# New order and bank tables for all engines of a two-layer graph network with attention

### What does this kernel compute?

```python
h = relu(layernorm(x))
for l in range(2):                                     # graph layers
    u_left = h @ (h @ W_left[l].T).T / sqrt(384)       # "G", then "U"
    u_right = h @ (h @ W_right[l].T).T / sqrt(384)
    u = u_left * triu(adj, 0) + u_right * triu(adj, 1).T
    e = exp(u) * adj
    att = e / (sum(e) + 1e-10)                         # "E"
    ctx = att @ (h @ W_lin[l].T + b_lin[l])            # "H", then "X"
    h = relu(layer_norm(ctx, ln_a[l], ln_b[l]))        # "X", "N"
x = x + h
c = relu(layernorm(x))                                 # "CL", "CT"
q, k, v = c @ Wq.T, c @ Wk.T, c @ Wv.T + bv            # "QK", "V"; 12 heads of 32
s = q @ k.T / sqrt(384) + 2 * adj                      # "S"
p = softmax(s), rows of zeros give 0                   # "EX", "R", "RS", "SC"
out = x + (p @ v) @ Wo.T + bo                          # "P" (transpose of p), "O", "Y"
```

### What was edited?

All five order tables and the bank table are replaced. Every table keeps its steps, but in another order, and some entries move over the iteration's border, so that their `behind` changes by one: for instance `(3, "S", 7)` of TensorE becomes `(2, "S", 7)`, and `(1, "T", 0, 1)`, the first entry of VectorE, becomes `(0, "T", 0, 1)` near the end. The code is unchanged. Parts of the two longest tables and the bank table are left out.

```diff
 TENSOR_ORDER = (
-    (3, "P", 3), (3, "S", 7), (1, "G", 0, 0), (2, "X", 1, 0), (2, "X", 1, 1), (1, "G", 0, 1), (3, "P", 4),
-    (1, "G", 0, 2), (3, "O", 0), (1, "H", 0, 0), (3, "S", 8), (1, "H", 0, 1), (3, "P", 5), (1, "U", 0, 0),
-    (2, "CT", 0), (3, "S", 9), (2, "CT", 1), (3, "P", 6), (1, "U", 0, 1), (3, "S", 10), (2, "QK", 0), (3, "P", 7),
-    (3, "S", 11), (2, "QK", 1), (1, "X", 0, 0), (3, "P", 8), (1, "X", 0, 1), (3, "O", 1), (2, "V", 0), (3, "P", 9),
-    (3, "P", 10), (1, "T", 1, 0), (3, "P", 11), (1, "T", 1, 1), (2, "V", 1), (3, "O", 2), (1, "G", 1, 0),
-    (2, "S", 0), (3, "Y", 0), (2, "S", 1), (3, "Y", 1), (1, "G", 1, 1), (2, "S", 2), (1, "G", 1, 2), (2, "QK", 2),
-    (2, "S", 3), (1, "H", 1, 0), (2, "P", 0), (1, "H", 1, 1), (2, "S", 4), (2, "S", 5), (1, "U", 1, 0),
-    (1, "U", 1, 1), (0, "T", 0, 0), (0, "T", 0, 1), (2, "S", 6), (2, "P", 1), (2, "P", 2),
+    (2, "X", 1, 0), (2, "X", 1, 1), (1, "G", 0, 1), (3, "O", 0), (1, "G", 0, 2), (3, "P", 4), (1, "H", 0, 0),
+    (3, "P", 5), (1, "H", 0, 1), (3, "S", 8), (1, "U", 0, 0), (2, "CT", 0), (2, "CT", 1), (1, "U", 0, 1),
+    (3, "S", 9), (3, "P", 6), (3, "S", 10), (3, "P", 7), (2, "QK", 0), (3, "S", 11), (2, "QK", 1), (3, "P", 8),
+    (3, "O", 1), (1, "X", 0, 0), (3, "P", 9), (1, "X", 0, 1), (2, "V", 0), (3, "P", 10), (3, "P", 11), (2, "V", 1),
+    (3, "O", 2), (1, "T", 1, 0), (2, "QK", 2), (1, "T", 1, 1), (3, "Y", 0), (2, "S", 0), (3, "Y", 1), (2, "S", 1),
+    (1, "G", 1, 0), (2, "S", 2), (1, "G", 1, 1), (2, "S", 3), (1, "G", 1, 2), (2, "P", 0), (1, "H", 1, 0),
+    (1, "H", 1, 1), (2, "S", 4), (1, "U", 1, 0), (1, "U", 1, 1), (0, "T", 0, 0), (0, "T", 0, 1), (2, "S", 5),
+    (2, "S", 6), (2, "P", 1), (2, "P", 2), (2, "P", 3), (2, "S", 7), (0, "G", 0, 0),
 )
 SCALAR_ORDER = (
-    (2, "E", 1, 1), (3, "EX", 4), (2, "EH", 1, 0), (2, "EH", 1, 1), (3, "EX", 5), (1, "G", 0, 0), (3, "P", 1),
-    (3, "EX", 6), (3, "SC", 4), (3, "P", 2), (3, "P", 3), (3, "SC", 5), (1, "G", 0, 1), (3, "EX", 7), (3, "SC", 6),
-    (3, "P", 4), (1, "G", 0, 2), (3, "P", 5), (1, "HH", 0, 0), (3, "EX", 8), (2, "CT", 0), (2, "CT", 1),
-    (1, "HH", 0, 1), (3, "SC", 7), (1, "E", 0, 0), (3, "O", 0), (3, "EX", 9), (3, "P", 6), (1, "E", 0, 1),
-    (1, "EH", 0, 0), (2, "QK", 0), (3, "SC", 8), (1, "EH", 0, 1), (3, "EX", 10), (3, "P", 7), (3, "EX", 11),
...
-    (0, "T", 0, 1),
+    (3, "P", 1), (3, "P", 2), (3, "P", 3), (1, "G", 0, 0), (3, "EX", 6), (1, "G", 0, 1), (3, "SC", 4), (3, "SC", 5),
+    (3, "O", 0), (3, "EX", 7), (3, "P", 4), (1, "G", 0, 2), (3, "P", 5), (3, "SC", 6), (3, "SC", 7),
+    (1, "HH", 0, 0), (2, "CT", 0), (2, "CT", 1), (1, "HH", 0, 1), (3, "EX", 8), (1, "E", 0, 0), (3, "P", 6),
+    (3, "EX", 9), (3, "SC", 8), (1, "E", 0, 1), (2, "QK", 0), (1, "EH", 0, 0), (3, "P", 7), (1, "EH", 0, 1),
...
+    (1, "EH", 1, 1), (2, "EX", 5),
 )
 VECTOR_ORDER = (
-    (1, "T", 0, 1), (3, "A", 5), (3, "R", 4), (3, "S", 6), (3, "RS", 4), (3, "A", 6), (3, "R", 5), (3, "S", 7),
...
-    (3, "R", 9), (3, "S", 11), (3, "A", 10), (3, "RS", 9), (3, "R", 10), (3, "A", 11), (1, "X", 0, 0),
-    (3, "RS", 10), (3, "R", 11), (1, "X", 0, 1), (3, "RS", 11), (1, "N", 0, 0), (1, "N", 0, 1), (3, "O", 1),
-    (1, "T", 1, 0), (1, "T", 1, 1), (0, "LNXa"), (3, "O", 2), (2, "QK", 1), (2, "V", 0), (2, "S", 0), (2, "V", 1),
-    (2, "S", 1), (3, "Y", 0), (2, "A", 0), (1, "G", 1, 0), (2, "R", 0), (2, "RS", 0), (3, "Y", 1), (2, "A", 1),
-    (2, "S", 2), (1, "G", 1, 1), (2, "A", 2), (0, "LNXb"), (1, "G", 1, 2), (2, "R", 1), (2, "S", 3), (2, "RS", 1),
-    (2, "R", 2), (2, "RS", 2), (1, "H", 1, 0), (2, "A", 3), (2, "QK", 2), (1, "H", 1, 1), (2, "S", 4), (2, "R", 3),
-    (2, "S", 5), (2, "RS", 3), (1, "U", 1, 0), (2, "A", 4), (1, "U", 1, 1), (0, "T", 0, 0),
+    (3, "A", 6), (3, "S", 7), (3, "R", 5), (3, "A", 7), (2, "X", 1, 0), (3, "RS", 5), (2, "X", 1, 1),
...
+    (3, "S", 10), (3, "O", 0), (3, "R", 9), (3, "A", 9), (2, "QK", 0), (3, "RS", 9), (3, "S", 11), (3, "A", 10),
+    (3, "R", 10), (3, "A", 11), (3, "RS", 10), (0, "LNXa"), (3, "R", 11), (3, "RS", 11), (1, "X", 0, 0),
+    (1, "X", 0, 1), (1, "N", 0, 0), (1, "N", 0, 1), (3, "O", 1), (3, "O", 2), (1, "T", 1, 0), (2, "QK", 1),
+    (1, "T", 1, 1), (2, "V", 0), (3, "Y", 0), (2, "S", 0), (0, "LNXb"), (2, "A", 0), (3, "Y", 1), (2, "S", 1),
+    (2, "S", 2), (2, "R", 0), (2, "R", 1), (2, "RS", 0), (2, "A", 1), (2, "V", 1), (2, "S", 3), (2, "RS", 1),
+    (2, "A", 2), (2, "R", 2), (1, "G", 1, 0), (1, "G", 1, 1), (1, "G", 1, 2), (2, "R", 3), (2, "RS", 2),
+    (2, "A", 3), (1, "H", 1, 0), (2, "RS", 3), (2, "QK", 2), (2, "S", 4), (1, "H", 1, 1), (1, "U", 1, 0),
+    (2, "A", 4), (1, "U", 1, 1), (0, "T", 0, 0), (0, "T", 0, 1), (2, "S", 5), (2, "A", 5), (2, "R", 4), (2, "S", 6),
+    (2, "RS", 4),
 )
 GPSIMD_ORDER = (
-    (2, "E", 1, 1), (2, "EL", 1, 0), (2, "EL", 1, 1), (2, "X", 1, 0), (2, "X", 1, 1), (1, "MASK"), (2, "CLp"),
-    (1, "HL", 0, 0), (1, "HL", 0, 1), (1, "E", 0, 0), (1, "E", 0, 1), (1, "EL", 0, 0), (1, "EL", 0, 1),
-    (1, "X", 0, 0), (1, "X", 0, 1), (0, "LNXp"), (2, "ACC"), (1, "HL", 1, 0), (1, "HL", 1, 1), (1, "E", 1, 0),
+    (2, "X", 1, 0), (2, "X", 1, 1), (1, "MASK"), (2, "CLp"), (1, "HL", 0, 0), (1, "HL", 0, 1), (1, "E", 0, 0),
+    (1, "E", 0, 1), (1, "EL", 0, 0), (1, "EL", 0, 1), (1, "X", 0, 0), (1, "X", 0, 1), (0, "LNXp"), (2, "ACC"),
+    (1, "HL", 1, 0), (1, "E", 1, 0), (1, "HL", 1, 1), (1, "E", 1, 1), (1, "EL", 1, 0), (1, "EL", 1, 1),
 )

 SYNC_ORDER = (
-    (0, "ldx"), (1, "ldat"), (2, "stack", 0), (2, "ldac"), (2, "stack", 1), (0, "ldan"), (3, "store"), (1, "ldres"),
-    (2, "stack", 2),
+    (0, "ldx"), (2, "stack", 0), (2, "ldac"), (2, "stack", 1), (3, "store"), (1, "ldres"), (2, "stack", 2),
+    (0, "ldan"), (0, "ldat"),
 )
...
```

### What does the profiler show before the change?

The page is one execution under the profiler, slowest core; times in us unless marked ns, Lnnn a source line. Parts: engine busy times, 40 slices in busy tenths (PEclk is TensorE's granted clock), DMA queues, the critical chain, the costliest instruction groups (busy, mean ns, idle before and its releaser), DMA issues.

```text
span 1875.5 us, 47574 instructions
## 1 busy us (share of the span) xinstructions
PE 1809.4 (96%) x13824; PEld 1715.7 (91%) x13824; DVE 1623.4 (87%) x5334; ACT 1316.3 (70%) x3751; POOL 558.5 (30%) x841
## 2 busy tenths in 40 slices
PE   4899999999999999999999999999999999999976
PEld 4789999999999999999999999999999999999964
DVE  5788889988889998889898888998888999888874
ACT  2267777777777776767777777777777777676766
POOL 1332323332223332232332322333222333223210
PEclk9899999999999999999999999999999999999985
DMA  5177565557656547756556755555765655675543
GB/s 167 50 102 111 84 91 81 91 91 109 97 76 88 91 84 108 109 78 83 85 92 98 109 87 86 81 91 90 109 97 76 89 92 85 106 109 79 77 71 56
DMA packets 149892, 171.52 MB, mean 91 GB/s; under 512 B 9824, under 2 KB 137568, under 8 KB 149856
## 3 DMA queue, kind: packets, MB, share of 16 engines
q1 hardware_dynamic: 149856, 171.09, 58.6%
HBM read 57.80 MB, written 12.58 MB: 38 GB/s over the span
## 4 chain that ended last, share of the span: by engine, by line
PE 92%; DVE 3%; DMA 2%; issue 1%; ACT 1%; SPq 0%; POOL 0%; DVEq 0%; ACTq 0%
PE ps_bank L794 64%; PE ps_bank L920 9%; PE ps_bank L877 7%; PE ps_bank L932 5%; PE ps_bank L910 5%; PE ps_bank L835 2%; DMA qk_stack<-qk_parts 2%; PE ps_bank L884 1%; DMA prob_t<-in_w 1%; SPq L339 0%; ACT prob L536 0%; DVE hT_lo L603 0%; DVE z L631 0%; DVE att L691 0%; DVE stats L610 0%
## 5 line engine op out<-in xcount | busy, mean ns | idle before, releaser
L545 ACT ACTIVATE prob<-prob,row_scale 128x256 f32<-128x256 f32 x768 | 343.8, 502 | 165.3 <-DVE row_scale L759 165.3
L536 ACT ACTIVATE prob<-neg_t,neg_max 128x256 f32<-128x256 f32 x768 | 382.6, 502 | 57.4 <-PE ps_bank L920 34.0
L738 DVE CUSTOM_DVE_ANT_0 neg_t<-ps_bank,adj_c 128x256 f32<-128x256 f32 x768 | 292.6, 418 | 76.3 <-PE ps_bank L910 65.6
L556 ACT ACTIVATE prob_t<-ps_bank 128x512 f32<-128x512 f32 x384 | 225.2, 596 | 98.5 <-PE ps_bank L920 89.2
L746 DVE TENSOR_REDUCE any_t<-neg_t 128x2 f32<-128x512 f32 x384 | 259.0, 675 | 0.0
L920 PE MATMUL ps_bank<-ident,prob 128*128 128x128 f32 x1536 | 220.7, 277 | 6.4 <-ACT prob L545 5.3
L920 PEld LDWEIGHTS ps_bank<-ident,prob 128*128 128x128 f32 x1536 | 183.3, 143 | 14.2 <-issue 4.8
L432 POOL TENSOR_TENSOR acc<-x,b_o 128x384 f32<-128x384 f32 x64 | 63.5, 1015 | 424.8 <-DMA out<-acc 424.8
L496 ACT ACTIVATE g_hi<-ps_bank 128x512 fp32r<-128x512 f32 x192 | 114.2, 595 | 105.9 <-PE ps_bank L794 105.9
L794 PE MATMUL ps_bank<-hT_hi,w_hi_left 128*128 128x256 f32 x576 | 168.5, 293 | 14.0 <-DVE hT_lo L603 14.0
L910 PE MATMUL ps_bank<-qk_stack 128*128 128x256 f32 x768 | 162.1, 300 | 10.1 <-DMA qk_stack<-qk_parts 7.8
(11 more groups left out here) (126 smaller groups left out, 5703.3 us busy)
## 6 DMA issues: line engine op xcount, KB each, us to landing
qk_stack<-qk_parts SPq DMA_DIRECT2D x384, 256.0 KB, 6.7
x_in<-in_x SPq DMA_DIRECT2D x32, 384.0 KB, 7.7
x<-in_x SPq DMA_DIRECT2D x32, 384.0 KB, 3.7
out<-acc SPq DMA_DIRECT2D x32, 384.0 KB, 6.0
adj_n<-in_adj SPq DMA_DIRECT2D x32, 256.0 KB, 8.3
adj_tr<-in_adj_t SPq DMA_DIRECT2D x32, 256.0 KB, 6.6
adj_c<-in_adj SPq DMA_DIRECT2D x32, 256.0 KB, 8.2
prob_t<-in_w SPq DMA_DIRECT2D x30, 192.0 KB, 2.4
```

What stands on the lines that cost most here:

```text
L536: ins = act.activation(prob[:, k % PROB_BUFS, i, :], neg_t[:, k % 2, i, :], ACT.Exp, bias=neg_max[:, col:col + 1], scale=-1.0, accum_out=r ...
L545: ins = act.activation(prob[:, k % PROB_BUFS, i, :], prob[:, k % PROB_BUFS, i, :], ACT.Copy, scale=row_scale[:, col:col + 1])
L556: act.activation(prob_t[:, :, 2 * pr:2 * pr + 2, qb * P:(qb + 1) * P], banks[BANK[step]][:, :].rearrange("p (a b m) -> p a b m", a=NB, b=2 ...
L738: ins = dve.tensor_tensor_reduce(neg_t[:, k % 2, i, :], banks[BANK[step]][:, i * NODES:(i + 1) * NODES], adj_c[:, qb, :], -2.0, BIG, ALU.a ...
```

### What were the times without the change?

| | |
|---|---|
| time, median of 3 runs | 1876.01 us (1873.68 to 1876.18) |
| the profiled execution | 1877.18 us, its span 1875.5 us |
| granted TensorE clock, mean | 0.983 |
| TensorE matmul busy | 1809.4 us (96%) |
| VectorE busy | 1623.4 us (87%) |
| ScalarE busy | 1316.3 us (70%) |
| GpSimd busy | 558.5 us (30%) |
| chain that ended last | PE 92%; DVE 3%; DMA 2%; issue 1%; ACT 1% |

### What did the forecast say?

The prediction took TensorE, busy for all of 176 to 1700 us, to bound the loop, and expected gains only in fill and drain: 1876.0 - 6.6 - 0.5 = 1868.9 us, given as 1869 us, range 1862 to 1880.

### Did it help?

New time over old: 1.111, so slower.

The changed kernel takes 2083.81 us (2082.61 to 2085.31, 4 runs), beside 1874.85 us for the kernel before: 1.111 times as long, 95% interval 1.110 to 1.113. That is 209 us more, and 204 us beyond the upper end of the range.

The account below looks back on a forecast made before the run.

Parts of the forecast that it names:

- this stretch can't shrink: Loop, 176 to 1700 us: TensorE is busy throughout and no matmul changes, so earlier inputs gain nothing; no term in the sum.
- The fill: Start of the kernel: the second hT split no longer waits behind a late weight piece; third g_lo at 26.5 us, 6.6 us less.
- The drain: End of the kernel: SC 7 goes ahead of EX 8 where the clock is 0.50; about 0.5 us less.
- The rival: Loop: late adj_tr load, masks or another hand-over makes TensorE wait 0.5 us in 29 iterations, 14.5 us; 1883.4 us; slower 0.18.

### Why was the prediction wrong?

**The main cause** of the 209 us is not in the order but in where VectorE's loop lies in its stream of instructions: with the same tables and 48 idle instructions (semaphore increments that nobody waits for) ahead of the loop, 202.7 of them were gone. The new tables move some steps over the iteration's border, so 12 more instructions stand ahead of the loop (its first is number 539 instead of 527), and a loop of 298 instructions that stayed resident no longer does. After each of its 27 jumps back five 8 KB packets of code come by DMA: VectorE stands still for 7.2 us, in which two of them come, and the other three come later, while it works. The old tables with twelve idle instructions ahead of the loop took 2132.0 us; the new ones took 1881.1 us with 48 ahead, 1887.7 us with 116, and 2091.0 us with 128. The first and the last of these four show 154 and 155 code packets, as many as the changed kernel, the other two 20 and 21.

The places of these four runs and of the two kernels (bad: 539 and 667; good: 527, 587 and 655) fit one rule, which is a reading of them and not more: the code is held in blocks of 128 instructions, and a loop that touches three of them stays, while one that touches four does not. Where the block borders lie follows only from the outcomes.

The Trainium skill, "Runtime: NRT & Kernel Launch", section "Instruction fetch mechanics", says that a taken branch whose target is outside the current window forces a DMA fetch of the target page before execution goes on. The trace agrees, with 7.2 us at each jump. The section gives blocks of 16 KiB, 256 instructions, and a window of two; here the packets of the queue whose count follows VectorE's loop have 8 KB, and 539 and 667 are both bad, which a window of two such blocks does not allow for a loop of 298, and the measurement decides.

**Where 7.5 us per graph come from.** A graph took 63.6 us in the loop, and 56.05 us with the 48 idle instructions. A third of the 7.2 us gap is the code's wait behind the loads of adj_n, adj_tr and x_in, issued 4.3, 1.7 and 0.7 us ahead of the jump: with them cut to a row the gap was 4.7 us. The rest was not taken apart; in the pass that was looked at, the second code packet is over 5.4 us after the gap's start, 1.6 us before VectorE goes on. TensorE has work for the first 4.5 us and then waits 4.3 us for a PSUM bank that VectorE reads just behind the jump. With shorter waits it is idle for 5.25 us per graph, and it loses 2.3 us more, as its granted clock is 0.50 for some five us of its work once it has stood still.

**The step that failed: "this stretch can't shrink", and so a loop put at nothing.** The prediction read that TensorE was busy for all of 176 to 1700 us, and that earlier inputs can't help an engine that waits for none. True as far as it went: with the loop in a good place TensorE was busy for 1400 of 1400 us again. But the sum then put nothing for the loop, as if a stretch that can't shrink couldn't grow. Measured, it grew by 7.95 us per graph (63.6 instead of 55.65), 7.55 of them from the place of the code. The step took the cost of an order for the work and the waits in it, and left out the code that carries it. That the second split of hT moves over the iteration's border was seen, for the fill; that such moves lengthen the code ahead of the loop was not.

**The fill, forecast as 6.6 us less** because the second split of hT no longer waits behind a late piece of the weights. Right in mechanism and about right in size: the third g_lo ran at 26.03 us (forecast 26.5) instead of 33.12, and the first V of graph 0 came 5.1 us earlier, 6.4 us in the run with 48 idle instructions. The loop hasn't begun there, so its place doesn't explain the difference of these two.

**The drain, forecast as 0.5 us less** because one scaling of scores goes ahead of an exponential. It was not tested by itself. On VectorE's timelines, from the first sum of Y of graph 28 to the end of the span, the trace with 48 idle instructions takes 154.8 us (from 1723.49) and that of the kernel before 155.9 (from 1719.54): 1.1 us less, from all moves in the drain together.

**The rival: the late load of adj_tr, the masks or another hand-over makes TensorE wait 0.5 us in each iteration, 1883.4 us.** It counted 29 iterations where the loop has 28 passes. Its time is close to what the new order takes once the loop lies well: 56.05 instead of 55.65 us per graph, 11.2 us in 28 passes, less the fill's 6.4, and 1881.1 us measured. Its mechanism held in part. No wait for adj_tr or the masks shows. A later hand-over does: the first G product of a graph, moved up to the end of the table, has its weight load wait 0.18 us for hT_lo, and that product and the score product ahead of it take 0.26 us longer although their neighbours are the same. The other 0.13 us is the net of steps whose neighbours changed; P directly ahead of O, for one, takes 0.53 us instead of the 0.35 that it took ahead of X. With the G product moved one step back the wait for hT_lo vanished, but a wait of 1.2 us for ScalarE's att_hi came, which the product had covered, and the kernel took 1913.6 us.

### What carries over to other kernels?

Count the instructions ahead of a hardware loop and in it, on each engine, whenever a change moves work over the loop's border, and look at the code queue on the page: packets that grow with the number of passes mean that code is fetched again in every pass. A few idle instructions ahead of the loop, placed where the engine waits anyway, cured it here (48 of them, 202.7 us), and they belong in the test of any new order before that order is judged. An engine that never waits for its inputs has nothing to gain from earlier ones; it can lose, as here, where a step is moved up to inputs that come just too late, or where steps of different kinds meet more dearly.

### What did the runs show of the hardware?

Idle instructions ahead of a loop are not free of effect: on VectorE, 12 of them cost 258 us with the old tables, and with the new ones 116 instead of 128 saved 203 us. Of the five code packets of a pass two come while VectorE stands still at the jump, and three later while it works. A code transfer shares the DMA engines with data: the gap at the jump fell from 7.2 to 4.7 us when three loads of 256 to 384 KB, issued in the 4.3 us ahead of it, were cut to a row. Semaphore increments on VectorE took about 0.1 us each (116 of them delayed its first work to 12.1 us).
